# Pad rows of the expert regions: their place in memory, and when they are written

### What does this kernel compute?

```python
def gnn(x, adj, kernel, bias, beta):
    scale = jnp.reciprocal(jnp.sum(adj, axis=1) + beta)
    agg = adj @ x + beta[:, None] * x
    return scale[:, None] * agg @ kernel + bias

def ffn(xf, Wr, br, W1, b1, W2, b2):          # 64 experts, top 2, 128 -> 256 -> 128
    logits = xf @ Wr + br
    topk_logits, topk_idx = jax.lax.top_k(logits, 2)
    gates = jax.nn.softmax(topk_logits, axis=1)
    combine = zeros((T, E)).at[arange(T)[:, None], topk_idx].add(gates)
    for e in range(E):
        h = relu(xf @ W1[e] + b1[e])
        out = out + combine[:, e:e + 1] * (h @ W2[e] + b2[e])
    return out

x = x + gnn(layernorm(x), adj, ...)
x = x + ffn(layernorm(x), ...)
```

### What does the change do?

The region of an expert becomes 128 rows longer, and its first 128 rows are the pad rows. Ranks count from 128 (the running count `seen` starts with 128 in one partition, and a product with ones adds it up), so a token never lies on a pad row. A tile of an expert with fewer than 128 tokens starts inside the pad rows, and the table that already made a last tile skip the rows done before now makes it skip the pad rows too; pad rows no longer carry a number that is out of bounds. The eight stores are issued by SyncE behind the last chunk load. GpSimd no longer waits for them; SyncE waits for them before it loads the first expert rows. The size of a region is 4224 rows instead of 4096; the weight load divides a tile's start row by it.

```diff
-PADS = ((0, 0, 1, 0, 1, 0, 0, 1), (0, 1, 0, 1, 1, 1, 1, 0))
-EXPERT_ROWS = N
-NO_ANSWER = 1 << 20
+EXPERT_ROWS = N + P
...
+        iota_next = sb("iota_next", [P, 1])
...
-            blocks = rows.rearrange("(e s r) c -> e s (r c)", e=E, r=PAD_RUN)
-            padded = 0
             for g in range(1, GROUPS):
                 for k in range(chunks_of(g)):
                     load_chunk(g, k)
-                    for _ in range(PADS[g - 1][k] if g <= len(PADS) else 0):
-                        start = padded // PAD_BLOCKS % 2 * E
-                        sp.dma_start(blocks[:, padded:padded + PAD_BLOCKS],
-                                     pad_rows[start:start + E, None, :].to_broadcast([E, PAD_BLOCKS, PAD_RUN * ROW])).then_inc(prefilled, 16)
-                        padded += PAD_BLOCKS
-            assert padded == P // PAD_RUN
+            blocks = rows.rearrange("(e s r) c -> e s (r c)", e=E, r=PAD_RUN)
+            for n in range(PAD_DMAS):
+                start = n % 2 * E
+                sp.dma_start(blocks[:, n * PAD_BLOCKS:(n + 1) * PAD_BLOCKS],
+                             pad_rows[start:start + E, None, :].to_broadcast([E, PAD_BLOCKS, PAD_RUN * ROW])).then_inc(prefilled, 16)
...
             wait_full_scattered(sp)
+            sp.wait_ge(prefilled, 16 * PAD_DMAS)
             for s in range(QUAD):
                 load_rows(sp, starts[s], s)
...
+            pool.iota(iota_next[:], [[0, 1]], base=1, channel_multiplier=1, allow_small_or_imprecise_dtypes=True)
...
+            pool.memset(seen[0:1, :], float(P))
             own.after(pool.memset(pad_rows[:], 0.0))
-            pool.memset(pad_rows[:].rearrange("p (r c) -> p r c", r=PAD_RUN)[:, :, ANSWER:ANSWER + 1], float(NO_ANSWER))
...
-                pool.wait_ge(prefilled, 16 * PAD_DMAS)
                 pool.wait_ge(z1_ready, g + 1)
...
-                own.after(v.tensor_copy(cnt_i[:], early_ps[:, 0:E]))
+                own.after(v.tensor_scalar(cnt_i[:], early_ps[:, 0:E], float(-P), None, ALU.add))
...
-                own.after(v.tensor_scalar(wanted, iota_part[:], first, float(P), ALU.subtract, ALU.mult))
+                own.after(v.tensor_scalar(wanted, iota_next[:], first, float(P), ALU.subtract, ALU.mult))
...
-                v.tensor_scalar(spare[:], last_ps[:, 0:E], float(-P), 0.0, ALU.add, ALU.max)
-                own.after(v.tensor_scalar(cnt_i[:], last_ps[:, 0:E], float(P - 1), None, ALU.add))
+                v.tensor_scalar(spare[:], last_ps[:, 0:E], float(-P), None, ALU.add)
+                own.after(v.tensor_scalar(cnt_i[:], last_ps[:, 0:E], -1.0, None, ALU.add))
...
-                own.after(v.tensor_scalar(wanted, iota_part[:], base, float(P), ALU.subtract, ALU.mult))
+                own.after(v.tensor_scalar(wanted, iota_next[:], base, float(P), ALU.subtract, ALU.mult))
```

### What does the profiler show before the change?

The page is one execution under the profiler, slowest core; times in us unless marked ns, Lnnn a source line. Parts: engine busy times, 40 slices in busy tenths (PEclk is TensorE's granted clock), DMA queues, the critical chain, the costliest instruction groups (busy, mean ns, idle before and its releaser), DMA issues.

```text
span 388.5 us, 8568 instructions
## 1 busy us (share of the span) xinstructions
PE 342.9 (88%) x2076; PEld 282.4 (73%) x2076; DVE 298.8 (77%) x916; ACT 167.5 (43%) x275; POOL 217.7 (56%) x219
## 2 busy tenths in 40 slices
PE   6999799998999999999998997898999999999300
PEld 2446587785786876868868986797999999998200
DVE  3768779969989899899895765975777777776177
ACT  2576384674674764855743112221112211121182
POOL 4460002018886857848758474767677777777500
PEclk9899899999999999999999999999999999999855
DMA  8999999899995996978969138888999999996196
GB/s 309 357 427 374 361 418 405 275 425 394 360 413 217 414 402 243 420 315 323 411 244 409 38 109 245 224 241 267 292 294 309 297 301 294 295 292 192 34 387 255
DMA packets 45561, 119.28 MB, mean 307 GB/s; under 512 B 7641, under 2 KB 19566, under 8 KB 37346
## 3 DMA queue, kind: packets, MB, share of 16 engines
q1 hardware_dynamic: 29090, 97.21, 67.3%
q10 hardware_dynamic: 11520, 13.26, 11.7%
q0 software_dynamic: 4928, 8.54, 6.0%
HBM read 104.02 MB, written 16.65 MB: 311 GB/s over the span
## 4 chain that ended last, share of the span: by engine, by line
PE 38%; DVE 28%; DMA 15%; ACT 9%; issue 4%; SPq 3%; POOL 1%; POOLq 0%; DVEq 0%; ACTq 0%
DVE adj_low L795 14%; DMA adj_ring<-adj_t 11%; PE bank L1209 8%; PE bank L1090 6%; ACT adj_high L655 5%; PE bank_pair L1223 4%; PE bank L1223 4%; ACT payload L670 3%; PE bank L1203 2%; PE bank L1108 2%; PE bank_pair L1220 2%; PE bank L1220 2%; DVE x_sb L1028 2%; DMA expert_answers<-adj_ring,ans 2%; PE bank L1104 2%
## 5 line engine op out<-in xcount | busy, mean ns | idle before, releaser
L795 DVE TENSOR_TENSOR adj_low<-adj_ring,adj_high 128x2048 fp32r<-128x2048 f32 x47 | 106.9, 2287 | 17.3 <-ACT adj_high L655 17.0
L592 POOL DMA_INDIRECT dispatched_rows<-payload,slot x64 | 90.3, 1411 | 46.6 <-issue 17.6
L655 ACT CAST adj_high<-adj_ring 128x2048 fp32r<-128x2048 f32 x47 | 89.5, 1905 | 54.6 <-DMA adj_ring<-adj_t 30.6
L597 POOL DMA_INDIRECT expert_answers<-adj_ring,ans x90 | 88.5, 984 | 31.6 <-issue 19.8
L1104 PE MATMUL bank<-adj_high,z_hi 128*128 128x512 f32 (+1 forms) x200 | 80.0, 404 | 0.6 <-ACT adj_high L655 0.6
L1105 PE MATMUL bank<-adj_high,z_lo 128*128 128x512 f32 (+1 forms) x200 | 75.3, 380 | 0.0
L1090 PE MATMUL bank<-adj_ring,z_sb 128*128 128x128 f32 (+2 forms) x240 | 64.9, 421 | 2.5 <-DVE z_sb L781 2.1
L990 DVE TENSOR_SCALAR adj_ring<-bank,adj_ring 128x128 f32<-128x128 f32 x184 | 55.9, 345 | 11.8 <-PE bank L1209 8.0
L1209 PE MATMUL bank<-xt_sb,adj_ring 128*128 128x128 f32 x368 | 56.2, 275 | 0.2 <-ACT xt_sb L682 0.2
L1090 PEld LDWEIGHTS bank<-adj_ring,z_sb 128*128 128x128 f32 x240 | 36.4, 194 | 24.4 <-issue 21.1
L1108 PE MATMUL bank<-adj_low,z_hi 128*128 128x512 f32 (+1 forms) x200 | 51.5, 382 | 0.3 <-DVE adj_low L795 0.3
(11 more groups left out here) (156 smaller groups left out, 419.6 us busy)
## 6 DMA issues: line engine op xcount, KB each, us to landing
adj_ring<-adj_t SPq DMA_DIRECT2D x64, 1024.0 KB, 9.2
adj_ring<-w_pack SPq DMA_DIRECT2D x52, 257.5 KB
adj_ring<-w_pack ACTq DMA_DIRECT2D x40, 257.5 KB
dispatched_rows<-pad_rows SPq DMA_DIRECT2D x8, 528.0 KB, 10.6
adj_ring<-expert_answers SPq DMA_DIRECT2D x8, 512.0 KB, 6.6
adj_ring<-dispatched_rows SPq DMA_DIRECT2D x52, 66.0 KB
adj_ring<-dispatched_rows ACTq DMA_DIRECT2D x40, 66.0 KB
out<-x_sb SPq DMA_DIRECT2D x8, 256.0 KB, 4.2
```

The costliest lines, as they stand in the source:

```text
L592: pool.indirect_dma_start(rows, bass.IndirectOffsetOnAxis(ap=slot[:, b, t, k:k + 1], axis=0), payload[:, b, t, k, :], None).then_inc(scatt ...
L597: pool.indirect_dma_start(y_tok, bass.IndirectOffsetOnAxis(ap=ans[:, s:s + 1], axis=0), y_sb[:, s, :], None, bounds_check=N * K - 1, oob_i ...
L655: nc.scalar.copy(high[:, m % PARTS], adj_sb[:, slot_of(g, k)]).then_inc(hi_ready, 1)
L795: v.tensor_tensor(low[:, m % PARTS], adj_sb[:, slot_of(g, k)], high[:, m % PARTS].bitcast(F32), ALU.subtract).then_inc(lo_ready, 1)
```

### What were the times without the change?

| | |
|---|---|
| median of 3 runs | 390.44 us (387.23 to 392.98) |
| the profiled execution's own time | 390.36 us |
| its span in the profile | 388.5 us |
| TensorE (matmul) busy | 342.9 us, 88% |
| VectorE busy | 298.8 us, 77% |
| GpSimd busy | 217.7 us, 56% |
| ScalarE busy | 167.5 us, 43% |
| DMA, mean | 307 GB/s, 119.28 MB in all |

### What was expected?

DMA was taken to bound the second to fourth group, VectorE the work from 127 us on. Early groups at VectorE's pace would gain 83.28 - 77.63 = 5.7 us, giving 384.7 us, from 381.0 to 389.5 us.

### Faster or slower?

Run time went down by 1.2%.

| | before | after |
|---|---|---|
| median | 389.96 us (387.23 to 394.62, 19 runs) | 384.80 us (383.72 to 387.45, 19 runs) |
| ratio | | 0.9875, 95% interval 0.9856 to 0.9895 |
| the profiled execution's own time, its span | 390.36, 388.5 us | 383.72, 381.8 us |
| VectorE's step that opens a group, first to seventh group | 44.64 to 204.86 us | 43.33 to 199.71 us |
| from there to the end of the span | 183.6 us | 182.1 us |

The step of the table is the reciprocal; the residual behind it (`x_sb`), which the chain of waits shows, starts 0.2 us later. The kernel became 1.25% faster, about 4.9 us. The profiled execution of after is the shortest of its 19 runs, so its span shows 6.7 us. Of these 5.15 are gained before the seventh group's step (204.86 - 199.71). The last 1.5 us belong to the stage of the experts.

What follows compares the result with a forecast made beforehand.

Steps and rivals of the forecast that it cites:

- The forecast gain: Three early groups, at 27.8 us each, would run at VectorE's pace of 25.9 us: 83.28 - 77.63 = 5.7 us.
- the first group's start: First group's residual on VectorE, read as able to start at 44.16 us, when the product before it ended.
- there is room where the stores go: DMA share is 0.43 from 210 to 220 us and 0.16 from 220 to 230 us; a store lands 10.6 us after issue.
- harmless as they stand behind the chunks in the same queue: Stores queued behind the chunks should be down before the first expert rows are wanted; no wait should appear.
- The strongest way to lose: Weight loads divide start rows by 4224: 0.15 us for each of 92 tiles, 13.8 us, about 398.5 us; given little.
- GpSimd's wait: The first groups' scatter no longer waits for the stores, but GpSimd is not what the chain shows there.

### Why was the prediction right, and where it was not?

**The main cause.** The change took eight stores of 528 KB out of a stretch that waits for chunk loads, and put them behind the last chunk load, where the DMA had room. With the stores alone put back between the early chunk loads, everything else of the change kept, the kernel took 391.69 us, 1.0029 of the kernel before (0.9997 to 1.0060): the whole gain of 1.25% hangs on the traffic of the stores in that stretch. The time of the kernel after, 384.80 us, is within 0.1 us of the 384.7 forecast, and that closeness is luck. The forecast took 5.7 us from 390.44 us, the median of three executions; the median of 19 is 389.96 us, and the gain is about 5 us, made up of other parts than the forecast named.

**The forecast gain, three early groups brought down to VectorE's pace of 25.9 us for 5.7 us in all, was right as a mechanism and mis-sized.** From the first to the fourth group's opening step the kernel before took 82.6 us (44.64 to 127.24), and not the 83.28 us of the forecast: its start had been read from the end of a product, while VectorE was still busy with a low part until 44.64 us. The kernel after took 78.7 us (43.33 to 122.05), and not three times 25.9 = 77.6 us. The second and third group do run at 25.9 us; the first took 26.95 us. So the three groups gave 3.9 us and not 5.7.

**The step that missed: the first group's start was taken as unmoved.** It came 1.3 us earlier (1.0 us in a second profiled execution), and 3.9 + 1.3 = 5.2 us is what the trace shows as gained before the seventh group's step. The first of the eight stores stood right behind the chunk load that the first product waits for. That load took 8.34 us in the kernel before and 6.94 us in the kernel after. With that store alone put back it took 7.67 us, and the product started at 42.93 us against 41.71; 0.5 us of that delay stood before the store was issued. So about half of the load's 1.4 us is shown to be this store's; the other half is not shown. The term that was too large by 1.8 us and the 1.3 us left out nearly cancelled, which made the sum right.

Why the first group doesn't reach 25.9 us is read from the trace alone, and no run tests it. ScalarE's timeline of the kernel after, at the rounding next to the step that opens the first and the third group:

```profile
44.77 1.92 ACT L652 CAST adj_high<-adj_ring 128x2048 fp32r<-128x2048 f32 x1 [3.21 <-PE bank L1105]
...
96.21 1.91 ACT L652 CAST adj_high<-adj_ring 128x2048 fp32r<-128x2048 f32 x1 [3.21 <-PE bank L1105]
```

Both wait for TensorE to release a buffer, but the first starts 1.44 us after the reciprocal that opens its group (43.33 us), the other 0.05 us after (96.16 us). TensorE is behind in the first group: it had been idle for 1.18 us ahead of its product at 41.71 us, waiting for a copy that ScalarE made only after rounding the chunk that it began at 39.17 us. Whether still less DMA traffic would bring this group to 25.9 us was not tried.

**That there is room where the stores go was right.** The DMA share from 210 to 220 us went from 0.43 to 1.02, and a store landed 14.8 us after issue (median) instead of the 10.6 us forecast, probably because eight follow one another. All were down by 224.0 us, and the first expert rows were asked for at 227.31 us. The room was not quite free: in the second profiled execution of the kernel after, a scatter of token rows issued at 207.60 us, with stores still landing, took 9.31 us to land and held ScalarE up for 0.6 us, and the steps behind it came some 0.2 us later for it.

**The stores were forecast to be harmless as they stand behind the chunks in the same queue; that is no protection in itself.** With one store issued about 0.4 us after a chunk load, that load took 7.67 us and not 6.94. The Trainium skill (DMA: Bandwidth & Descriptors, section "Two DMAs through the same engine are not ordered") says that within one queue of one DMA engine descriptors start in order but are pipelined. The trace agrees as far as it goes: the load ahead of the store was slowed, by some 0.7 us. Behind the last load no chunk load was left to delay.

**The strongest way to lose, a division by 4224 in each weight load, was rightly given little.** The register operations ahead of a weight load, of SyncE's queue, by line in the kernel before and after (shortest, median, longest ns):

```profile
L387 SPq FUSED_REGOPS  x52: 72/80/103, 229.4 to 352.4; - x52
```

```profile
L386 SPq FUSED_REGOPS  x52: 72/85/103, 224.8 to 345.9; - x52
```

The median is 5 ns longer, and even that is not the division: with the same division and the stores put back early it was 80 ns. The prediction had priced 150 ns a tile; 62 ns for each of 92 tiles would have used up the 5.7 us of gain.

**GpSimd's wait.** The prediction held that it was not on the path. With the stores early but without that wait, the first scatter moved from 85.7 to 69.5 us, and the kernel, at 391.69 us, was no faster than before.

### What carries over to other kernels?

Bulk traffic that nobody needs soon belongs where no later load is urgent: behind the last load of the stage, and not merely where the DMA share is below one. Making it possible may take a change of layout, as here, where tokens no longer overwrite the pad rows and so no longer have to wait for them. To size such a gain, read the pace of the stage from the same step of the same engine in each group, its own start included, and ask whether the first group can reach that pace at all.

### What did the runs show of the hardware that was not expected?

- Room in the mean DMA share is not room for a store. With two stores of 528 KB in each of four groups, where the DMA share was about 0.87, the chunk load issued behind the second store of a group took 11.7 to 12.5 us against 10.1 to 10.3 us without stores, and the four groups took 106.1 us instead of 103.5.
- The stage of the experts differs between executions by more than many changes: from the seventh group's step to the end, 182.1 and 183.6 us in two profiled executions of the kernel after, and up to 185.8 us with one store moved. In the second of those two, the chain holds a wait for expert rows that the first one's does not have:

```profile
253.35 5.40 DMA adj_ring<-dispatched_rows
```

Such a wait stands in the chain of the kernel before too (4.78 us), and with the stores early (5.09 us), the first store early (5.47 us) or the stores in the fourth to seventh group (4.70 us); the first execution is the exception. What delays these rows stays open.
